# Gathers issued twelve tiles ahead into sixteen slots, and eight slots for output rows, in a routed expert stage

## The diff under test

The number of slots for gathered tiles (`NG`) goes from 8 to 16, that of slots for output rows (`NY`) from 4 to 8. How far the gathers run ahead is a constant of its own, `AHEAD` = 12, where it was `NG` = 8. The gathered tiles move to the space of `on`, the output rows to that of `rope`. A gather waits for the transposes of the tile that had its slot 16 tiles earlier, and the first four behind the initial twelve need no such wait.

```diff
-NW, NG, NY, NR, NX = 3, 8, 4, 4, 4
+NW, NG, NY, NR, NX = 3, 16, 8, 4, 4
+AHEAD = 12
...
-        gathered = rope[:].rearrange("p a s -> p (a s)").rearrange("p (n d) -> p n d", n=NG)
+        gathered = on_words[:, 4 * S:8 * S].rearrange("p (n d) -> p n d", n=NG)
...
-        ry = cf[:].rearrange("p (n d) -> p n d", n=NY)
+        ry = rope[:].rearrange("p a s -> p (a s)").rearrange("p (n d) -> p n d", n=NY)
...
                     pool.wait_ge(sem("slots_known"), 1)
-                    for i in range(NG):
+                    for i in range(AHEAD):
                         gather(i)
                 if kind == "rdown":
                     i, = args
...
                     eng.indirect_dma_start(routed[:, :], bass.IndirectOffsetOnAxis(ap=target[:, i:i + 1], axis=0),
                                            ry[:, i % NY, :], None).then_inc(sem(f"routed_stored{i % NY}"), 16)
-                    if i + NG < TILES:
-                        helper_filled(pool, helper_of["gathered", i // 2])
-                        gather(i + NG)
+                    if i + AHEAD < TILES:
+                        if i + AHEAD >= NG:
+                            helper_filled(pool, helper_of["gathered", (i + AHEAD - NG) // 2])
+                        gather(i + AHEAD)
```

## The computation

```python
def _L1_ffn_ref(x, gate_w, gate_b, sh_w1, ..., ew1, eb1, ew2, eb2):
    router_probs = softmax(einsum('bsd,de->bse', x, gate_w) + gate_b)
    expert_values, expert_indices = top_k(router_probs, k=2)
    expert_values = expert_values / (sum(expert_values, axis=-1, keepdims=True) + 1e-09)
    h = gelu(einsum('bsd,edi->bsei', x, ew1) + eb1)
    all_outputs = einsum('bsei,eid->bsed', h, ew2) + eb2
    one_hot = jax.nn.one_hot(expert_indices, E, dtype=x.dtype)
    weights_E = (one_hot * expert_values[..., None]).sum(axis=2)
    moe_out = einsum('bse,bsed->bsd', weights_E, all_outputs)
    return x + _mlp(x, sh_w1, sh_b1, sh_w2, sh_b2) + moe_out
x = x + _L1_ffn_ref(_layernorm(x), ...)
```

## Baseline

| What | Value |
|---|---|
| Median of 3 runs | 1226.99 us (1222.31 to 1229.34) |
| Profiled execution, its own time | 1221.52 us |
| Its span in the profile | 1219.7 us |
| TensorE (PE) busy | 994.1 us (82%) |
| VectorE (DVE) busy | 784.9 us (64%) |
| ScalarE (ACT) busy | 703.1 us (58%) |
| GpSimd (POOL) busy | 348.7 us (29%) |
| Mean granted TensorE clock | 0.901 |
| Chain that ended last | PE 52%, DVE 14%, issue 8%, ACT 4%, DMA 3%, POOL 2% |

### One profiled run, no edit

The page is one execution under the profiler, slowest core; times in us unless marked ns, Lnnn a source line. Parts: engine busy times, 40 slices in busy tenths (PEclk is TensorE's granted clock), DMA queues, the critical chain, the costliest instruction groups (busy, mean ns, idle before and its releaser), DMA issues.

```text
span 1219.7 us, 23964 instructions
## 1 busy us (share of the span) xinstructions
PE 994.1 (82%) x8098; PEld 531.8 (44%) x8098; DVE 784.9 (64%) x1869; ACT 703.1 (58%) x1277; POOL 348.7 (29%) x375
## 2 busy tenths in 40 slices
PE   3999888988999788999978888988789984675553
PEld 1122222223554455777644222222267762575552
DVE  3777788864454677776667887888266538532225
ACT  1465676866566566788843786777654443433321
POOL 5000202021000554566532522153100000444542
PEclk8587799979999799999988998999899987788887
DMA  6030102001110000010010220221000000454446
GB/s 218 1 96 5 53 10 70 18 1 51 33 36 6 18 19 19 19 28 27 19 44 14 84 66 35 58 87 52 36 1 10 10 10 16 147 155 157 155 149 181
DMA packets 50441, 67.47 MB, mean 55 GB/s; under 512 B 6646, under 2 KB 33559, under 8 KB 50132
## 3 DMA queue, kind: packets, MB, share of 16 engines
q1 hardware_dynamic: 44948, 52.40, 14.3%
q0 software_dynamic: 5376, 13.54, 3.4%
HBM read 49.20 MB, written 17.24 MB: 54 GB/s over the span
## 4 chain that ended last, share of the span: by engine, by line
PE 52%; DVE 14%; issue 8%; ACT 4%; DMA 3%; POOL 2%; SPq 1%; DVEq 0%; POOLq 0%; ACTq 0%
PE pv L1406 7%; PE mx L1352 4%; PE small L1280 4%; PE small L1282 4%; PE small L1281 4%; DVE mneg L1707 3%; PE mx L1280 3%; PE mx L1282 3%; PE mx L1281 3%; PE small L1382 2%; PE small L1413 1%; DVE xn L1665 1%; PE small L1441 1%; PE mx L1501 1%; PE pv L1403 1%
## 5 line engine op out<-in xcount | busy, mean ns | idle before, releaser
L1162 ACT ACTIVATE pt<-small 128x512 f32<-128x512 f32 (+1 forms) x608 | 330.2, 598 | 181.6 <-PE small L1382 109.9
L1707 DVE TENSOR_REDUCE mneg<-mx 128x1 f16<-128x512 f32 x512 | 323.0, 685 | 81.2 <-PE mx L1352 79.6
L1352 PE MATMUL mx<-ks,qs 32*128 32x512 f16 x512 | 136.5, 420 | 49.1 <-DVE mneg L1707 31.8
L1406 PE MATMUL pv<-pt,va 128*32 128x512 f32 x1024 | 155.3, 682 | 3.2 <-ACT pt L1162 3.0
L1212 ACT ACTIVATE pt<-small,b 128x512 f32<-128x512 f32 x160 | 109.8, 688 | 71.8 <-PE small L1282 64.3
L1382 PE MATMUL small<-qm,ks 32*128 32x512 f16 x512 | 127.8, 410 | 7.0 <-ACT pt L1162 6.9
L1352 PEld LDWEIGHTS mx<-ks,qs 32*128 32x128 f16 x512 | 32.1, 92 | 231.3 <-issue 209.8
L991 POOL TENSOR_TENSOR rstd<-veps,minus_half 128x4 f32<-128x4 f32 x24 | 24.7, 1031 | 363.3 <-DVE veps L1654 363.3
L778 POOL TENSOR_TENSOR cross<-pt,cross 128x512 f16<-128x512 f32 x54 | 64.1, 1189 | 71.9 <-ACT cross L1085 41.9
L1280 PE MATMUL mx<-w2h,cross 128*128 128x128 f16 x432 | 81.7, 225 | 2.7 <-DVE mneg L1707 1.7
L1282 PE MATMUL mx<-w2h,cross 128*128 128x128 f16 x432 | 81.6, 225 | 0.0
(11 more groups left out here) (303 smaller groups left out, 2340.3 us busy)
## 6 DMA issues: line engine op xcount, KB each, us to landing
ks<-halves SPq DMA_DIRECT2D x26, 256.0 KB, 2.7
qs<-halves SPq DMA_DIRECT2D x26, 256.0 KB
qs<-planes SPq DMA_DIRECT2D x48, 128.0 KB, 2.2
planes<-ch SPq DMA_DIRECT2D x40, 128.0 KB, 2.3
w1f<-halves SPq DMA_DIRECT2D x13, 256.0 KB
w2f<-halves SPq DMA_DIRECT2D x13, 256.0 KB
w1f<-in_w SPq DMA_DIRECT2D x10, 256.0 KB, 2.7
w2f<-in_w SPq DMA_DIRECT2D x10, 256.0 KB, 2.6
```

Of the source, the lines that this page charges most:

```text
L1162: eng.activation(pt[0:rows, t % NPT, :], small[0:rows, score_bank[u], :], ACT.Exp, scale=scale)\
L1352: mm(mx[:, u % NMX, :], qs[r, slot_of[ph, n], tile(qt)], ks[r, ks_slot[ph, n], :], start=True, stop=True)\
L1406: last = mm(out, vals, pt[:, t, :], start=kt == 0, stop=kt == QT - 1)
L1707: eng.tensor_reduce(mneg[:, n % 2, qt, r:r + 1], mx[:, u % NMX, :], AX.X, ALU.max, negate=True)\
```

## A guess before measuring

The prediction took the loop to be bound by latency from product to store to gather to transposes. Of 49.4 us of waits about 4 us stay as new waits, so 1227 - 46 = 1181 us, between 1170 and 1196 us.

## Measured

Change in run time: -4.4%.

The changed kernel takes 1174.24 us (median of 4 runs, 1169.61 to 1176.98), the kernel before in the same comparison 1228.16 us (1222.31 to 1230.55): ratio 0.9564, 95% interval 0.9516 to 0.9611. About 54 us are gone. The profiled span is 1173.8 us, against 1219.7 us before. That is only 45.9 us less, because the stage starts later in the execution profiled after (first gather at 1049.2 us, before at 1043.9 us); the stage itself, to the start of the last store of output rows, is 51.4 us shorter.

The account below looks back on a forecast made before the run.

Parts of the forecast that it names:

- The cause: Routed stage: latency from product to store to gather to transposes binds the loop; TensorE waits 15 times, 49.4 us in all.
- new waits: Routed stage after the change: with three rates close together, 4 us of waits stay, or a little more.
- GpSimd's rate: Routed stage: 66 stores and gathers at 1.28 us per issue, 84 us, up to 90 where issues are longer.
- TensorE's own time: Routed stage: TensorE without the waits needs about 96 us for the tiles.
- The DMA estimate: Routed stage: DMA moves about 305 GB/s at full use, so 84 us for the tiles.
- the way to a slower time: Routed stage: colliding transfers bring a 1.5 us weight wait at 39 tiles, 58 us, giving 1236 us; slower had chance 0.02.

## Review

### Why the prediction was right, and what it mis-sized

The prediction was 1181 us, between 1170 and 1196 us, against 1174.24 us measured; before it was 1228.16 us in the same comparison.

**The cause was named rightly.** The main cause of the gain is the lead of the gathers. In the kernel before, TensorE stood 49.4 us in 15 waits before the transposes of gathered tiles, because the gather of tile i+3, needed in step i, was issued only after the store of tile i-5. The changed kernel with nothing but the lead put back from 12 to 8 tiles took 1228.36 us and showed 48.5 us in 15 such waits, with sixteen gather slots, eight output slots and the new places of the buffers all kept. With a lead of 12 the waits are 10.1 us in 6.

The trace of the kernel before shows the path piece by piece:

```profile
1111.20 0.29 DVE L1926 COPY cf<-mx 128x128 f32<-128x128 f32 x1
...
1111.77 1.46 POOL L1073 DMA_INDIRECT routed<-cf,target  x1 [2.57 <-DVE cf L1926]
```

The output rows are copied at 1111.20 us, stored from 1111.77, the next gather follows at 1113.54 and the transposes start at 1117.21 us. That is 6.0 us from the copy to the transposes, of which one step of TensorE's other work covered only about 1.5 us; the remaining 4.48 us were idle. Two tiles more of lead put two more steps of work over this path, and with a lead of ten the wait fell to 12.0 us and the time to 1178.31 us, so ten tiles gave all but a few us of the gain of twelve.

In the Trainium skill, the page "DMA: Bandwidth & Descriptors", section "Anatomy of one DMA — SWDGE (gpsimd) path", gives such a DMA a nearly constant cost of about 2.0 us plus its bytes at 436 GB/s; for a gather of 64 KB that is an estimate of 2.15 us. The trace before lies somewhat above that estimate: its gathers landed after 3.0 us in the median and none before 2.3 us. After the change the median is 4.3 us, twice the estimate, with the DMA engines 0.80 instead of 0.52 busy. The measurement decides: here the landing time isn't constant.

**The new waits were too small in the sum.** The prediction let 4 us of new waits stay, or a little more. TensorE still idles 93.65 - 80.41 = 13.2 us of the stage, 10.1 of it before the transposes. The prediction had GpSimd's rate nearly right: 66 issues at 1.28 us, 84 to 90 us from the first store on, against 91.9 us in the trace after (1065.05 to 1156.96 us). It only did not let this rate hold TensorE up in the middle. GpSimd waited for output rows in the kernel before (1060 to 1203 us):

```profile
POOL routed L1073 <- DVE cf L1926: 60.9, 21, 5.6
```

and hardly does after (1040 to 1160 us):

```profile
POOL routed L1074 <- DVE rope L1928: 5.0, 8, 1.8
```

In the middle of the stage it goes from store to gather with no gap but 0.30 us, and TensorE runs away from it. Copies and stores of the changed kernel, paired in their order, show the distance grow. These are the copy and the store of tile 20:

```profile
1110.07 0.29 DVE L1928 COPY rope<-mx 128x128 f32<-128x128 f32 x1 [0.40 <-PE mx L1284]
```

```profile
1120.40 0.99 POOL L1074 DMA_INDIRECT routed<-rope,target  x1 [0.30 <-DVE rope L1928]
```

The store starts 10.3 us after the copy, where it was 0.6 us for tile 0; by tile 34 GpSimd has caught up again (0.6 us). (That the second row names VectorE as releaser means little: its gap is the usual 0.30 us, and the copy was long done.) Leaving out the stores of odd tiles, half of them, took the waits before the transposes away (one of 1.6 us stayed) and 8.2 us off the stage, though the gathers still landed after 4.1 us in the median. So the waits came from gathers that GpSimd's queue issued late.

The prediction also put nothing down for slower landing, and this sets a part of their size. At the six waits the transposes start 4.3 to 5.1 us after the start of the gather that they need, 4.6 us in the median; at the fifteen of the kernel before it was 2.9 to 4.8 us, 3.6 us in the median. By estimate 6 x 1.0 = 6 us of the 10.1 us are this difference. A kernel with faster landing alone wasn't run.

**TensorE's own time was too long in the sum.** The prediction took 96 us for TensorE without the waits, from a stage in which it stood still before nearly every pair of tiles, and so put a change of its busy time at nothing. With most of the pauses gone, the same matmuls took 80.41 us instead of 94.25. In these two stretches (1050.75 to 1195.86 us before, 1056.10 to 1149.75 us after) the mean granted clock is 0.87 before and 0.96 after, which is the two levels of 1.2 and 2.4 GHz mixed with more of the upper; within the stage after it is 1.00 from 1080 to 1100 us, where TensorE was busy 19.49 of 20 us (columns: stretch, its length, busy time of each engine, clock, DMA share, GB/s):

```profile
1080.00:1100.00 20.00, 19.49 (x324) 19.01 (x321) 12.22 (x28) 12.19 (x25) 15.73 (x15) 1.00 0.87 279
```

The lower level follows pauses, though not each one. Before, TensorE stood idle for 4.48 us up to 1134.10 us, and from there to 1137.00 us the granted clock was 0.62. After, it was 0.50 from 1113.21 to 1116.00 us, behind a wait of 2.09 us, but 1.00 from 1124.19 to 1127.00 us, behind the wait of 2.27 us. Scaling 94.25 us by 0.87 / 0.96 gives 85 us, so the clock explains the larger part of the 13.8 us; the rest I can't place, and matmul ends are modelled in the trace. The two errors are of opposite sign: 13.2 - 4 = 9 us more idle time, 13.8 us less work. That they nearly cancel was luck: the forecast lies 7 us from the measured time with two terms that are off by more than that. The 5 us between them are of the size of this miss, but the runs of one kernel spread over 7 to 8 us, so the account can't be closer.

**The DMA estimate held.** The prediction took 305 GB/s for the DMA engines at full use, from the DMA queues of the kernel before. After the change the stretch shows 247 GB/s at a share of 0.80, which is 309. The price of the way to a slower time, a weight wait of 1.5 us at each of 39 tiles, didn't come: the waits for weights add up to about 3 us. When half of the stores were left out, they rose to 7.6 us, which is still far from the 58 us of that way.

**What the eight slots for output rows did: nothing measurable.** With four slots and all else as changed the kernel took 1170.1 us (ratio to the kernel before 0.955, interval 0.9508 to 0.9591; the change has 0.9564, interval 0.9516 to 0.9611). VectorE's copies then waited 26.2 us for stores, and the stage was still 106.6 against 106.8 us. Whether the sixteen gather slots cost or bring anything against twelve wasn't tried.

### What to carry to other kernels

When an engine stands still at the same place in every round and the profile names no releaser, follow the order of the issuing queue back to the work whose end lets the transfer start, add up the path, and compare it with the work that the lead covers: here 6.0 us from the copy of the output rows to the transposes, against 1.5 us of TensorE's work. Nearly all of the gain comes once the path is covered (ten tiles here), and then the next limit is the rate of the queue that issues, 1.28 us for each of two issues per tile (a lead above twelve wasn't tried). Pauses removed from TensorE can give more than their own length: here its busy time fell by 13.8 us as well, for the larger part with the granted clock. And a longer wait on an engine beside the path (26.2 us on VectorE) can cost nothing.

### What the runs showed of the hardware that was not expected

- The same matmuls of the stage took 94.25 us of TensorE with 50.9 us of pauses among them (granted clock 0.87), and 80.41 us with 13.2 us (0.96).
- Gathers of 64 KB landed after 3.0 us in the median with the DMA engines at 0.52, and after 4.3 us at 0.80; GpSimd's median time to issue one stayed at 0.968 us.
